# The first layer norm's normalisation moved from VectorE to GpSimd in a two-layer adaLN kernel

## What was changed

In all batches but the first, GpSimd normalises the tokens of the first layer norm, directly ahead of its two products at place 25, and VectorE does not do it at places 13 and 14. The operation and its tiles are the same: four calls of 128x128, each with a mean and an inverse deviation per partition. GpSimd waits for its own inverse deviation first. The first batch's four calls stay on VectorE.

```diff
@@ -549,6 +549,11 @@
 
                     if isinstance(b, int) and b == 1:
                         pool.wait_ge(s["mix0_done"], 2)
+                    pool.wait_ge(s["ln0_rs"], 2 * (b + 1))
+                    for t in range(NT):
+                        nc.gpsimd.tensor_scalar(x_hat[0][:, t], x_in[:, q, t], mean_var[0][:, t, 0:1],
+                                                rstd[0][:, t:t + 1], ALU.subtract,
+                                                ALU.mult).then_inc(s["ln0_hat"], 1)
                     pool.wait_ge(s["ln0_hat"], NT * (b + 1))
                     stand_alone(pool, b)
                     pool.wait_ge(s["mod_loaded"], 16 * (b + 1))
@@ -1181,7 +1186,7 @@
                             dve.wait_ge(s[ready], (16 if n == 0 else 1) * (b + 1))
                         ln_stats(n, b, src, T - start)
                     start = (T_HAT0, T_HAT1, T_HAT2, T_HAT3)[n]
-                    if T in (start, start + 1):
+                    if n > 0 and T in (start, start + 1):
                         normalize(n, b, src, T - start)
                 if T == T_SUM and not first:
                     rms_sum(b)
```

## What the kernel has to compute

```python
def _layernorm(x, axis=-1, eps=1e-05):
    m = jnp.mean(x, axis=axis, keepdims=True)
    v = jnp.var(x, axis=axis, keepdims=True)
    return (x - m) / jnp.sqrt(v + eps)

x = L0_attn_x                                        # (8, 512, 128)
mod = (_silu(L0_c) @ L0_wmod).reshape(L0_c.shape[0], 6, 1, -1)
...
h = _layernorm(x, axis=-1) * (1 + ca) + sa           # the layer norm of the change
x = x + ga * _L0_attn_ref(h, ...)                    # rmsnorm, W_in, tanh, sigmoid, scan, W_out
h = _layernorm(x, axis=-1) * (1 + cb) + sb
x = x + gb * _L0_ffn_ref(h, ...)
...
h = _layernorm(x, axis=-1) * (1 + ca) + sa
x = x + ga * _L1_attn_ref(h, ...)                    # causal softmax attention, 16 heads
h = _layernorm(x, axis=-1) * (1 + cb) + sb
x = x + gb * _L1_ffn_ref(h, ...)
```

## The kernel as it stood

| | |
|---|---|
| time, median of 3 runs | 540.36 us (537.18 to 540.79) |
| profiled execution | 535.92 us, span 534.1 us |
| granted clock, mean | 0.922 |
| TensorE busy | 435.0 us, 81% |
| VectorE busy | 381.0 us, 71% |
| ScalarE busy | 288.4 us, 54% |
| GpSimd busy | 234.0 us, 44% |
| chain of waits, by engine | TensorE 37%, VectorE 28%, issue 12%, GpSimd 12%, ScalarE 4%, DMA 3% |

### Profiler output for the unedited kernel

One profiled execution on the slowest core, in us unless ns is written; L12 is line 12 of the kernel. 1 busy time (PEld: TensorE's weight loads), 2 busy tenths in 40 slices (PEclk: granted clock), 3 DMA queues, 4 the chain that ended last, 5 costly groups with the idle time before them and its releaser, 6 DMA issues.

```text
span 534.1 us, 15173 instructions
## 1 busy us (share of the span) xinstructions
PE 435.0 (81%) x6066; PEld 255.5 (48%) x6066; DVE 381.0 (71%) x1061; ACT 288.4 (54%) x523; POOL 234.0 (44%) x366
## 2 busy tenths in 40 slices
PE   7587567867897979688978896889888968978986
PEld 4465244344444544455445444554555534544465
DVE  5755447697859897998798979986898648765232
ACT  1021601475675467657755776578556745654611
POOL 3223833554562566456835673668153404201110
PEclk9699977699889899999988999999899969978899
DMA  5200380055026302540273026302720371100010
GB/s 140 79 21 1 104 104 24 23 134 102 3 72 127 65 2 65 134 86 3 79 133 72 4 76 134 73 5 90 114 35 3 116 107 18 25 7 2 2 26 21
DMA packets 40772, 32.45 MB, mean 61 GB/s; under 512 B 7157, under 2 KB 39414, under 8 KB 40702
## 3 DMA queue, kind: packets, MB, share of 16 engines
q1 hardware_dynamic: 36782, 29.18, 25.5%
q10 hardware_dynamic: 3920, 2.31, 2.2%
HBM read 19.43 MB, written 11.56 MB: 58 GB/s over the span
## 4 chain that ended last, share of the span: by engine, by line
PE 37%; DVE 28%; issue 12%; POOL 12%; ACT 4%; DMA 3%; SPq 2%; POOLq 0%; DVEq 0%; ACTq 0%
DVE row_max L1149 8%; PE pv_bank L873 7%; PE row_bank L831 5%; PE col_bank L849 5%; POOL rstd L481 4%; PE end L776 3%; DVE stats L1001 3%; PE front L776 2%; DVE x_hat L1016 2%; PE front L958 2%; PE front L770 2%; PE front L962 2%; SPq L348 2%; PE end L770 2%; DVE feed L1198 2%
## 5 line engine op out<-in xcount | busy, mean ns | idle before, releaser
L1149 DVE TENSOR_REDUCE row_max<-row_bank 128x1 f32<-128x384 f32 (+3 forms) x448 | 184.4, 453 | 75.0 <-PE row_bank L814 74.0
L687 ACT ACTIVATE probs<-col_bank 128x512 f32<-128x512 f32 x288 | 166.5, 594 | 88.1 <-PE col_bank L814 86.2
L831 PE MATMUL row_bank<-k_stack,q_stack 48*64 48x512 bf16 (+7 forms) x1024 | 120.3, 311 | 23.6 <-DVE row_max L1149 17.0
L849 PE MATMUL col_bank<-q_stack,k_stack 51*64 51x512 bf16 (+7 forms) x1024 | 117.9, 307 | 14.3 <-DMA q_stack<-max_rows 7.9
L873 PE MATMUL pv_bank<-probs,v_aug 128*32 128x256 f32 (+3 forms) x1536 | 97.4, 352 | 0.0
L831 PEld LDWEIGHTS row_bank<-k_stack,q_stack 48*64 48x64 bf16 x1024 | 39.7, 109 | 104.9 <-DVE row_max L1149 64.0
L814 PE MATMUL row_bank<-mask_row,identb 64*64 64x128 bf16 (+1 forms) x576 | 65.0, 222 | 0.0
L814 PE MATMUL col_bank<-mask_col,identb 64*64 64x128 bf16 (+1 forms) x576 | 64.2, 219 | 0.0
L849 PEld LDWEIGHTS col_bank<-q_stack,k_stack 51*64 51x64 bf16 x1024 | 39.0, 107 | 31.3 <-ACT probs L687 10.8
L481 POOL TENSOR_TENSOR rstd<-var_eps,neg_half 128x4 f32<-128x4 f32 x32 | 36.8, 1151 | 18.4 <-DVE var_eps L1010 16.0
L873 PEld LDWEIGHTS pv_bank<-probs,v_aug 128*32 128x32 f32 x1536 | 33.0, 110 | 21.0 <-issue 6.8
(11 more groups left out here) (161 smaller groups left out, 749.0 us busy)
## 6 DMA issues: line engine op xcount, KB each, us to landing
k_stack<-k_parts SPq DMA_DIRECT2D x14, 384.0 KB, 8.1
q_parts<-qk_part SPq DMA_DIRECT2D x8, 384.0 KB, 2.5
q_stack<-q_parts SPq DMA_DIRECT2D x16, 192.0 KB
k_parts<-qk_part SPq DMA_DIRECT2D x7, 384.0 KB, 2.6
mod<-mod_rows SPq DMA_DIRECT2D x8, 320.0 KB, 3.3
x_in<-in_L_attn_x SPq DMA_DIRECT2D x8, 256.0 KB, 2.9
q_stack<-q_parts SPq DMA_DIRECT2D x16, 128.0 KB
q_stack<-max_rows SPq DMA_DIRECT2D x128, 3.0 KB
```

The lines of the kernel that those rows point to most:

```text
L687: nc.scalar.activation(probs[:, g % 2, k], col_bank[(g + k) % 2][:, :], ACT.Exp)\
L831: pe.matmul(dst[row:row + HP, c0:c0 + size], q_stack[row:row + HALF, q, t, HP * i:HP * (i + 1)], k_stack[row:row + HALF, q, t, 0:size], st ...
L849: pe.matmul(dst[HP - row:2 * HP - row, c0:c0 + size], k_stack[row:row + KB, q, t, HP * i:HP * (i + 1)], q_stack[row:row + KB, q, t, HP * i:L],
L1149: op = nc.vector.tensor_reduce(dst[:, pair, i:i + 1], src[:, c0:c0 + HP * (i + 1)], AX_X, ALU.max)
```

## A guess before measuring

VectorE, all but saturated where it normalises the new tokens, and TensorE were taken to pace each other there. 540.4 - 3.9 (VectorE's gain) + 1.0 (moved collisions) = 537.5 us, 8 times in 10 between 532 and 543 us.

## On the chip

Slower: a run takes 0.84% more time than it did.

The changed kernel takes 544.98 us (median of 22 runs, 539.66 to 553.47) against 538.54 us before (22 runs, 534.81 to 541.34). The ratio is 1.0084, 95% interval 1.0052 to 1.0116: slower, by some 0.8%. The medians are over all runs; the ratio leaves out runs that were disturbed, which is why it is smaller than the ratio of the medians.

What follows compares the result with a forecast made beforehand.

Steps and rivals of the forecast that it cites:

- The price of one call on GpSimd: GpSimd, ahead of its two products: 0.4 us a call, 1.6 us for four; waits absorb the delay in most batches.
- The gain on VectorE: VectorE, seven batches without the four calls: at most 7 x 1.11 = 7.8 us, half counted, 3.9 us won.
- The disturbance of two engines at work: VectorE beside GpSimd: shorter calls in the last layer norm, long products later beside score-bank reads; 1 us lost in all.
- The way to a slower kernel that I had named: GpSimd's call takes 0.7 us or more, sum 1.2 us later per batch: 546.9 us; slower by over 1% given 0.13.

## Looking back

### Why the prediction was wrong

I had forecast 537.5 us, 8 times in 10 between 532 and 543 us, a small gain; the kernel became slower, 544.98 us against 538.54 us, ratio 1.0084 (1.0052 to 1.0116). The forecast also started from 540.4 us, a median of 3 runs, 1.9 us above that of 22.

**The main cause** is that GpSimd's four calls take 3.2 us at a place of its stream where it had only 2.0 us to spare. Before, GpSimd waited there 0.73 us for the modulation rows, then 0.62 us ahead of its difference for the last feed-forward part and 0.68 us ahead of the sum that opens the third layer norm. The overrun makes that sum 1.1 us late, and it now runs beside VectorE's mix (the operation that prepares ffn_out for the last feed-forward part of another batch), which takes 1.74 us instead of 0.74. TensorE waits 1.11 us for the mix. Two runs enclose this cause. With the four calls ten places earlier in GpSimd's stream (place 15 and not 25), where it was idle for 4.9 us, the kernel took as long as before (ratio 1.0000, 0.9953 to 1.0046). With only two of the four calls at place 25, 1.59 us, it lost nothing either (0.9966, 0.9934 to 0.9998). So neither the work on GpSimd nor the place costs by itself; the overrun does.

Step by step:

- **The price of one call on GpSimd, estimated at 0.4 us: this step failed.** It measured 0.81 us, twice as much. I had taken it between a two-input product of the same size, 0.45 us, and an operation of the same kind on 4 columns, 0.23 us. The second has 4 columns only, and the first is another operation; neither row bounded a call with two values per partition on 128 columns. The rest of that step holds with the right price: 3.2 less 0.7 for the modulation rows, less 0.62 and 0.68, leaves 1.2 us, and the trace shows 1.1 us. With 0.4 us the same sum came out below zero, and so I put no loss there.
- **The gain on VectorE, counted as half of 7.8 us: not seen.** With the normalisation left out altogether the ratio was 0.9985 (0.9929 to 1.0041), and with all four calls at place 15 it was 1.0000. The calls stood in VectorE's stream with no idle time around them, but the 1.11 us that they took came back at once as two waits for TensorE, 0.45 and 0.63 us. That I saw a wait only 10 us later in the trace before did not mean that there was slack only there: TensorE's results were due just behind the calls. A small gain is not excluded: with two of the four calls moved the kernel was 0.3% faster.
- **The disturbance of two engines at work, counted as 1 us in all: too small.** One mix lost 1.0 us in each of four turns, 4 us of VectorE's time. I had looked at where the calls would lie, and not at what they would push in front of VectorE six places later.
- **The way to a slower kernel that I had named is the one that was taken, with terms of its own that were off.** I had written that a call of 0.7 us or more would make the sum 1.2 us late and the time 546.9 us; 544.98 us was measured. By the same waits a call of 0.7 us makes it only 0.8 us late; 1.2 us needs the 0.81 us that was measured. I had the delay in seven batches at 1.2 us each; the lengthened mix came in four, where attention and all other stages run together, and in three turns the sum still has idle time ahead of it, 4.5, 0.67 and 0.68 us. In that reckoning I had left out both the collision with the mix and the fall of TensorE's clock behind it. That the figure came within 2 us is luck.

Separating the collision did not help: with GpSimd's sum held back until the mix was through, the mix took 0.75 us, VectorE then waited 1.45 us for the sum, and the kernel was 2.2% slower than before (1.0098 to 1.0345). The sum came still later there, by some 1.0 us, so this shows that a late sum costs without the collision too, but not how much 1.1 us alone would cost.

On that collision, the Trainium skill, page SBUF — State Buffer, section SBUF: two separate sides, says that VectorE and GpSimd share a pair of ports as an exclusive lock, and that a VectorE operation with two inputs in SBUF and a GpSimd operation that reads SBUF block each other for a whole instruction. The trace agrees as far as it goes: the mix, called at 248.08 us while the sum ran, ended 0.55 us after the sum's end at 249.27 us, as if most of its 0.74 us had been done only then.

TensorE's clock adds to the loss. In the changed kernel TensorE's wait for the mix was followed by 3 us at the lower of its two levels, and the mean granted clock was 0.903 against 0.922. From the start of the mix to VectorE's row maxima some 11 us later the kernel before took 10.92 us, the changed kernel 13.01 us, and the changed kernel with idle products in TensorE's wait, where the clock stayed up, 11.92 us: in this turn 1.0 us was lost by the longer mix, and 1.1 us with the clock. Over three whole turns the traces put the clock's share at some 3.6 of 10.7 us, an estimate from how much longer a turn at a lower clock took before. Over the whole kernel this is not settled. With the idle products the ratio was 1.0118 (1.0078 to 1.0158), so the loss is there without that fall; how much the falls add was not separated, since the idle products take time as well.

### What to carry to other kernels

Before work is moved to an engine that looks half idle (44% busy here), add up the waits in its stream from that place to the next result that someone else needs, 2.0 us here, and hold the price of the moved work against that sum. Take the price from a row of the same operation at the same size on that engine, or bound it from above; when no row has it, let the range reach the case in which it is twice the guess. And the same work can cost nothing some places earlier: the free time of an engine counts only where it lies.

### What the runs showed of the hardware that I had not expected

A normalising call (subtract and multiply by one value each per partition, 128x128 in float32) takes 0.81 us on GpSimd and 0.33 us on VectorE, while a product of two 128x128 tiles takes GpSimd 0.45 us: with one tile as input instead of two it is 1.8 times slower. The Trainium skill, page GPSIMD Engine Reference, section 4.1, calls one-input operations on GpSimd roughly line-rate and two-input ones about twice slower than on VectorE. For this call the trace differs, 2.5 times VectorE's time, and the measurement decides.
